# First attention: the mask is added by VectorE inside its pass for the maximum, and the five orders of work are new

**Trace summary.** The page is one execution under the profiler, slowest core; times in us unless marked ns, Lnnn a source line. Parts: engine busy times, 40 slices in busy tenths (PEclk is TensorE's granted clock), DMA queues, the critical chain, the costliest instruction groups (busy, mean ns, idle before and its releaser), DMA issues. The chain is left out here.

```text
span 3069.2 us, 60378 instructions
## 1 busy us (share of the span) xinstructions
PE 2724.8 (89%) x20578; PEld 2415.7 (79%) x20578; DVE 2044.3 (67%) x5302; ACT 1430.0 (47%) x3028; POOL 1000.7 (33%) x906
## 2 busy tenths in 40 slices
PE   7999999958999999997799999999858899679997
PEld 6998898847888888886688888888847688577886
DVE  6777777637777777774577777777647355484554
ACT  5666676624555555553355555555426111062111
POOL 2222222224333333331343333333224333263332
PEclk8999999969999999998799999999979899889998
DMA  1011110022222222222222222222234101041100
GB/s 64 26 31 34 35 34 31 23 92 71 80 64 68 82 63 69 78 67 76 73 73 72 68 75 67 67 80 63 66 108 137 60 28 35 30 132 38 42 28 21
DMA packets 222985, 188.10 MB, mean 61 GB/s; under 512 B 22356, under 2 KB 204504, under 8 KB 221912
## 3 DMA queue, kind: packets, MB, share of 16 engines
q1 hardware_dynamic: 203224, 174.42, 17.7%
q10 hardware_dynamic: 19584, 11.35, 1.2%
HBM read 89.95 MB, written 44.04 MB: 44 GB/s over the span
## 5 line engine op out<-in xcount | busy, mean ns | idle before, releaser
L1292 ACT ACTIVATE b_sb_probs<-b_sb_probs,b_sb_neg_top,b_sb_r_norm 128x256 f32<-128x256 f32 x512 | 265.7, 590 | 155.4 <-DVE b_sb_neg_top L1400 154.4
L1212 POOL TENSOR_TENSOR b_sb_r_norm<-b_sb_squares,b_sb_power 128x8 f32<-128x8 f32 x64 | 105.0, 1641 | 705.6 <-DVE b_sb_squares L1359 705.6
L2166 ACT ACTIVATE c_sb_kern_hi<-c_sb_kern 128x512 fp32r<-128x512 f32 x128 | 80.8, 632 | 428.3 <-DVE c_sb_kern L2186 428.3
L2143 POOL TENSOR_TENSOR c_sb_kern_lo<-c_sb_kern,c_sb_kern_hi 128x512 fp32r<-128x512 f32 x128 | 166.7, 1303 | 312.9 <-ACT c_sb_kern_hi L2166 312.9
L118 PE MATMUL psum<-b_sb_fT_lo,b_sb_w_hi 128*128 128x256 f32 x768 | 229.6, 299 | 27.9 <-DVE b_sb_fT_lo L1462 27.9
L2182 DVE SCALAR_TENSOR_TENSOR c_sb_kern<-psum,cu_bias 128x512 f32<-128x512 f32 x128 | 88.4, 691 | 246.4 <-PE psum L120 246.3
L1393 DVE CUSTOM_DVE_ANT_0 b_sb_probs<-psum,b_sb_mask_now 128x256 f32<-128x256 f32 x512 | 196.6, 421 | 64.5 <-PE psum L1539 57.7
L120 PE MATMUL psum<-b_sb_fT_hi,b_sb_w_hi 128*128 128x256 f32 x768 | 218.5, 285 | 0.0
L119 PE MATMUL psum<-b_sb_fT_hi,b_sb_w_lo 128*128 128x256 f32 x768 | 217.8, 284 | 0.0
L1329 ACT ACTIVATE b_sb_gate<-psum,b_sb_b 128x256 f32<-128x256 f32 x192 | 90.6, 474 | 271.8 <-PE psum L120 271.7
L118 PE MATMUL psum<-c_sb_kern_lo,cu_v_hi 128*128 128x512 f32 x512 | 206.9, 404 | 2.9 <-POOL c_sb_kern_lo L2143 2.9
(11 more groups left out here) (309 smaller groups left out, 9014.1 us busy)
## 6 DMA issues: line engine op xcount, KB each, us to landing
b_sb_v_prev<-b_sb_v_now SPq DMA_DIRECT2D x64, 260.0 KB, 2.3
b_sb_kT_hi<-b_sb_kT_hi SPq DMA_DIRECT2D x64, 256.0 KB, 2.5
b_sb_kT_lo<-b_sb_kT_lo SPq DMA_DIRECT2D x64, 256.0 KB, 2.6
Y<-b_sb_y SPq DMA_DIRECT2D x128, 128.0 KB, 1.7
b_sb_res<-Y SPq DMA_DIRECT2D x64, 128.0 KB, 2.2
b_sb_h_in<-Y ACTq DMA_DIRECT2D x128, 64.0 KB, 1.8
b_sb_x_f<-Y SPq DMA_DIRECT2D x128, 64.0 KB, 1.9
b_sb_res_f<-Y SPq DMA_DIRECT2D x64, 128.0 KB, 2.1
```

What stands on the lines that cost most here:

```text
L1212: pool.tensor_tensor(r, s, p, ALU.pow).then_inc(r_ready[b], 1)
L1292: ins = act.activation(probs[b][:, n, :], probs[b][:, n, :], ACT.Exp, bias=neg_top[b][:, n:n + 1], scale=r_norm[b][:, h:h + 1])
L2143: pool.tensor_tensor(kern_lo[n][:], kern[n][:], kern_hi[n][:].bitcast(F32), ALU.subtract)\
```

**Old kernel.**

- time, median of 3 runs: 3072.92 us (3065.4 to 3076.16)
- the profiled execution, its time and span: 3070.95 us, 3069.2 us
- mean granted TensorE clock (1 is full speed): 0.949
- busy in the whole span: PE 89%, DVE 67%, ACT 47%, POOL 33%
- first layer, busy in the 540 us from 60 to 600 us: PE 518.8, DVE 403.9, ACT 370.3, POOL 144.0 us
- instructions: 60378

**Task.**

```python
q, k = _rope(q), _rope(k)                       # k, v repeated to 16 heads
scores = jnp.einsum('bhqd,bhkd->bhqk', q, k) / jnp.sqrt(jnp.float32(HD))
valid = (col <= row) & (row - col < WINDOW)     # WINDOW = 64
scores = jnp.where(valid, scores, jnp.float32(-1000000000.0))
attn = jax.nn.softmax(scores, axis=-1)
out = jnp.einsum('bhqk,bhkd->bhqd', attn, v)
x = x + (out @ Wo + bo)
h2 = _layernorm(x, g2, b2)
return x + jax.nn.gelu(h2 @ Wf1 + bf1, approximate=False) @ Wf2 + bf2
```

**Modification.** TensorE no longer writes the mask: the first of the two products that make a head's scores starts its columns anew. VectorE goes over each head's 128 columns in one fused instruction that adds the mask, writes the masked scores to `probs` in SBUF and keeps their maximum, four such instructions a bank in place of one maximum over the bank; the bank is free after them. ScalarE takes the exponentials in place in SBUF and no longer gives the bank back. The rounded identity, the two tiles of the mask repeated four times, and their set-up are gone. The lists of all five engines are new; TensorE's shifts span 0 to -2 where they spanned 0 to -3.

```diff
@@ -219,28 +219,26 @@
     both = range(BATCH)
 
     order = {
-        "sp": [("vshift", 1, -2), ("vshift", 0, -2), ("load", 0, 0), ("moments_y", 0, -4), ("load_r", 0, -2),
-               ("finish", 0, -5), ("values", 0, -2), ("values", 1, -2), ("load", 1, 0), ("consts", 0, 0)],
-        "dve": [("norm_f", 0, -3), ("finish", 0, -5), ("down", 0, -4), ("turn_p", 0, -2), ("moments", 1, -1),
-               ("scores2", 1, -2), ("norm", 0, -1), ("setup_a", 0, -1), ("turn_f", 0, -3), ("values", 0, -2),
-               ("down", 1, -4), ("turn_p", 1, -2), ("norm", 1, -1), ("turn_h", 0, -1), ("moments_y", 0, -4),
-               ("values", 1, -2), ("turn_h", 1, -1), ("rope", 0, -1), ("gelu", 0, -3), ("rope", 1, -1), ("gelu", 1, -3),
-               ("parts", 0, -1), ("out", 0, -2), ("parts", 1, -1), ("setup_f", 0, -1), ("out", 1, -2), ("moments_f", 0, -2),
-               ("moments", 0, 0), ("scores", 0, -1), ("gelu", 2, -3), ("gelu", 3, -3), ("scores2", 0, -1), ("scores", 1, -1)],
-        "pe": [("up", 3, -3), ("turn_qk", 0, -1), ("turn_qk", 1, -1), ("setup_f", 0, -1), ("scores", 0, -1),
-               ("scores2", 0, -1), ("scores", 1, -1), ("down", 0, -3), ("turn_p", 0, -1), ("turn_p2", 0, -1),
-               ("turn_f", 0, -2), ("scores2", 1, -1), ("values", 0, -1), ("turn_p", 1, -1), ("down", 1, -3),
-               ("turn_p2", 1, -1), ("up", 0, -2), ("turn_h", 0, 0), ("setup_a", 0, 0), ("values", 1, -1), ("turn_h", 1, 0),
-               ("project", 0, 0), ("turn_o", 0, -1), ("up", 1, -2), ("project", 1, 0), ("turn_o", 1, -1), ("up", 2, -2),
-               ("out", 0, -1), ("out", 1, -1)],
-        "act": [("turn_o", 1, -2), ("gelu", 2, -3), ("parts", 1, -1), ("setup_f", 0, -1), ("turn_qk", 0, -1),
-               ("turn_qk", 1, -1), ("gelu", 3, -3), ("scores", 0, -1), ("scores2", 0, -1), ("scores", 1, -1),
-               ("turn_p2", 0, -1), ("turn_f", 0, -2), ("scores2", 1, -1), ("turn_p2", 1, -1), ("turn_h", 0, 0),
-               ("gelu", 0, -2), ("turn_h", 1, 0), ("rope", 0, 0), ("turn_o", 0, -1), ("gelu", 1, -2), ("rope", 1, 0),
-               ("parts", 0, 0)],
-        "pool": [("with_bias", 1, -2), ("norm_f", 0, -3), ("moments_y", 0, -4), ("rope", 0, -1), ("parts", 0, -1),
-                ("rope", 1, -1), ("parts", 1, -1), ("moments_f", 0, -2), ("moments", 0, 0), ("scores2", 1, -1),
-                ("with_bias", 0, -1), ("scores2", 0, -1), ("moments", 1, 0)],
+        "sp": [("load", 1, -1), ("consts", 0, -1), ("finish", 0, -5), ("values", 1, -3), ("load_r", 0, -3),
+               ("vshift", 1, -2), ("vshift", 0, -2), ("moments_y", 0, -4), ("load", 0, 0), ("values", 0, -2)],
+        "dve": [("parts", 1, -2), ("setup_f", 0, -2), ("norm_f", 0, -3), ("down", 0, -4), ("scores", 0, -2),
+               ("scores2", 0, -2), ("scores", 1, -2), ("norm", 0, -1), ("setup_a", 0, -1), ("turn_f", 0, -3),
+               ("turn_p", 0, -2), ("down", 1, -4), ("scores2", 1, -2), ("turn_h", 0, -1), ("values", 0, -2), ("norm", 1, -1),
+               ("turn_p", 1, -2), ("moments_y", 0, -4), ("gelu", 0, -3), ("rope", 0, -1), ("finish", 0, -4),
+               ("turn_h", 1, -1), ("moments", 0, 0), ("gelu", 1, -3), ("values", 1, -2), ("gelu", 2, -3), ("moments", 1, 0),
+               ("parts", 0, -1), ("rope", 1, -1), ("gelu", 3, -3), ("out", 0, -2), ("out", 1, -2), ("moments_f", 0, -2)],
+        "pe": [("up", 0, -2), ("turn_h", 0, 0), ("setup_a", 0, 0), ("values", 0, -1), ("turn_p", 1, -1), ("up", 1, -2),
+               ("project", 0, 0), ("turn_p2", 1, -1), ("turn_o", 0, -1), ("turn_h", 1, 0), ("up", 2, -2), ("values", 1, -1),
+               ("up", 3, -2), ("project", 1, 0), ("turn_o", 1, -1), ("out", 0, -1), ("out", 1, -1), ("turn_qk", 0, 0),
+               ("down", 0, -2), ("scores", 0, 0), ("turn_qk", 1, 0), ("setup_f", 0, 0), ("scores2", 0, 0), ("turn_f", 0, -1),
+               ("scores", 1, 0), ("down", 1, -2), ("turn_p", 0, 0), ("turn_p2", 0, 0), ("scores2", 1, 0)],
+        "act": [("gelu", 1, -3), ("turn_o", 0, -2), ("parts", 0, -1), ("gelu", 2, -3), ("gelu", 3, -3), ("turn_o", 1, -2),
+               ("rope", 1, -1), ("turn_qk", 0, -1), ("parts", 1, -1), ("setup_f", 0, -1), ("turn_qk", 1, -1),
+               ("scores", 0, -1), ("scores2", 0, -1), ("turn_f", 0, -2), ("turn_p2", 0, -1), ("scores", 1, -1),
+               ("turn_h", 0, 0), ("scores2", 1, -1), ("gelu", 0, -2), ("rope", 0, 0), ("turn_p2", 1, -1), ("turn_h", 1, 0)],
+        "pool": [("parts", 1, -1), ("with_bias", 0, -1), ("moments_f", 0, -2), ("with_bias", 1, -1), ("moments", 0, 0),
+                ("scores2", 0, -1), ("scores2", 1, -1), ("moments", 1, 0), ("moments_y", 0, -3), ("rope", 0, 0),
+                ("norm_f", 0, -2), ("parts", 0, 0), ("rope", 1, 0)],
     }
     halves = {"scores": (0, 2), "scores2": (1, 3)}
     fc = A_FC
@@ -251,7 +249,6 @@
             return ctx.enter_context(nc.sbuf_tensor("a1_" + n, shape, dt))
 
         ident = sb("ident", [P, P])
-        ident_r = sb("ident_r", [P, P], F32R)
         e0 = sb("e0", [P, P], F32R)
         ones = sb("ones", [P, P])
         zero = sb("zero", [1, D])
@@ -268,7 +265,6 @@
         bo = sb("bo", [P, D])
         rope = sb("rope", [P, NT, 2, A_HD])
         mask = sb("mask", [P, 2, P])
-        mask4 = [sb(f"mask4{k}", [P, 4, P], F32R) for k in range(2)]
         w1 = sb("w1", [P, KC, fc * P])
         w1_hi = sb("w1_hi", [P, KC, fc * P], F32R)
         w1_lo = sb("w1_lo", [P, KC, fc * P], F32R)
@@ -336,10 +332,10 @@
         def each(n):
             return [sem(f"a1_{n}{b}") for b in both]
 
-        (gb_in, wqkv_in, consts_in, wo_in, ffn_in, consts_ready, rows_ready, w_hi_ready, w_ready, b_full, b_ready, mask_ready,
+        (gb_in, wqkv_in, consts_in, wo_in, ffn_in, consts_ready, rows_ready, w_hi_ready, w_ready, b_full, b_ready,
          f_hi_done, f_split, f_bias_full, f_bias_done, zeroed) = (sem(f"a1_{n}") for n in (
              "gb_in", "wqkv_in", "consts_in", "wo_in", "ffn_in", "consts_ready", "rows_ready", "w_hi_ready", "w_ready",
-             "b_full", "b_ready", "mask_ready", "f_hi_done", "f_split", "f_bias_full", "f_bias_done", "zeroed"))
+             "b_full", "b_ready", "f_hi_done", "f_split", "f_bias_full", "f_bias_done", "zeroed"))
         x_loaded, var_ready, rstd_ready, xn_ready, xb_ready, h_hi_ready = (
             each(n) for n in ("x_loaded", "var_ready", "rstd_ready", "xn_ready", "xb_ready", "h_hi_ready"))
         turned, rope_ready, hi_ready, parts_ready, v_ready, v_moved, v_shifted, k_moved = (
@@ -535,11 +531,9 @@
                     act.wait_ge(top_ready[ms[0]][b], 2 * t + n + 1)
                     for j in range(4):
                         h = 4 * m + j
-                        ins = act.activation(probs[b][:, h, :], main.out(t, (f"s{m}", b), 512)[:, j * P:(j + 1) * P], ACT.Exp,
+                        ins = act.activation(probs[b][:, h, :], probs[b][:, h, :], ACT.Exp,
                                              bias=neg_top[b][:, h:h + 1], scale=float(A_HD) ** -0.5)
-                    main.read(t, ins, (f"s{m}", b))
-                    main.wait_drained(act, t, (f"s{m}", b))
-                    act.sem_inc(p_ready[ms[0]][b], 1)
+                    ins.then_inc(p_ready[ms[0]][b], 1)
 
             def scores(t, b):
                 exps(t, b, halves["scores"])
@@ -603,10 +597,7 @@
                 dve.tensor_copy(b_hi[:], bqkv[:]).then_inc(b_ready, 1)
                 dve.wait_ge(b_ready, 2)
                 dve.tensor_tensor(b_lo[:], bqkv[:], b_hi[:].bitcast(F32), ALU.subtract).then_inc(b_ready, 1)
-                dve.tensor_copy(ident_r[:], ident[:]).then_inc(mask_ready, 1)
                 dve.wait_ge(consts_in, 64)
-                for k in range(2):
-                    dve.tensor_copy(mask4[k][:], mask[:, k:k + 1, :].broadcast_to([P, 4, P])).then_inc(mask_ready, 1)
 
             def setup_f(t, _):
                 if t > 0:
@@ -674,8 +665,14 @@
             def tops(t, b, ms):
                 for m in ms:
                     main.wait_full(dve, t, (f"s{m}", b))
-                    own.link(dve.tensor_reduce(top[b][:, 4 * m:4 * m + 4],
-                                                  main.out(t, (f"s{m}", b), 512).rearrange("p (j k) -> p j k", j=4), AX.X, ALU.max))
+                    for j in range(4):
+                        h = 4 * m + j
+                        ins = dve.tensor_tensor_reduce(
+                            out=probs[b][:, h, :], in0=main.out(t, (f"s{m}", b), 512)[:, j * P:(j + 1) * P],
+                            in1=mask[:, min(t, 1), :], scale=1.0, scalar=-3.0e38,
+                            op0=ALU.add, op1=ALU.max, accum_out=top[b][:, h:h + 1])
+                    main.read(t, ins, (f"s{m}", b))
+                    main.wait_drained(dve, t, (f"s{m}", b))
                     dve.tensor_scalar(neg_top[b][:, 4 * m:4 * m + 4], top[b][:, 4 * m:4 * m + 4], -float(A_HD) ** -0.5, None,
                                       ALU.mult).then_inc(top_ready[ms[0]][b], 1)
 
@@ -827,13 +824,8 @@
```

(7 more changed lines are left out.)

**Forecast.** The prediction took TensorE to bound the first layer: 40 us saved there, about a quarter kept because VectorE, nearly full, causes waits, so 10 us in all and 3062 us, between 3028 and 3102.

**Effect.** Faster: a run takes 1.5% less time than it did.

| | before | after |
|---|---|---|
| time, median | 3071.7 us (4 runs, 3065.4 to 3076.16) | 3024.46 us (4 runs, 3020.57 to 3028.31) |
| ratio after to before, 95% interval | | 0.9848 (0.9824 to 0.9871) |
| span of the profiled execution | 3069.2 us | 3026.5 us |
| mean granted TensorE clock | 0.949 | 0.953 |
| last normalisation of the first layer (`y_out`) starts at | 635.3 us | 588.2 us |

The account below looks back on a forecast made before the run.

Parts of the forecast that it names:

- TensorE bounds the layer: First layer, about 620 us: of 60 us TensorE is busy for 57, VectorE for 45, ScalarE for 41.
- 0.31 us a product: TensorE's stream, first layer: each of 128 mask products removed saves about 0.31 us, 2.5 us a step, 40 us in all.
- the price of VectorE's pass: First layer: four passes with their reads take about 1.5 us, 0.8 us more per bank, 104 us in all.
- the term: First layer: VectorE's waits now land on the step, leaving TensorE about a quarter of its saving, 10 us in all.
- a VectorE that sets the pace: First layer: a step takes 38.5 us, 17 us more in all, 3090 us; chance of slower 0.34.
- the range (3028 us): Whole kernel: the time was expected between 3028 and 3102 us; 3028 us is the lower end.
- the return of the bank: TensorE's scores, first layer: bank free before the exponentials, so they lose a wait of 15.4 us; named as a saving.

**Why the prediction was right in its sign and wrong in its size.**

**The main cause of the measured 47 us** is that a bank of scores comes free after VectorE's pass and no longer after ScalarE's exponentials. With the mask added by VectorE, TensorE's products gone and the old lists kept, but the bank given back after the exponentials, the kernel took 3078.69 us, no less than the 3071.6 us of the kernel before; with the early return added it took 3042.86 us (the kernel before took 3067.17 us beside it), and with the new lists 3024.46 us. Under the old lists the early return was thus worth 36 us by these medians, 30 us by the ratios to the kernel before. Taking it away from the final kernel made that 3228.81 us.

The freed time of TensorE is the other large part: putting the 128 mask products back into the final kernel made it 3052.49 us, 28 us more, and the 0.5% that this kernel still gains on the one before is what early return and new lists bring without it. Under the old lists and with the late return the freed time brought nothing, since TensorE then waited 26.7 us for VectorE's remainder of the GELU (`mid_lo`, an operand of the feed-forward products), in 500 us of the layer, where it had waited 3.8 us before, which is about what the products had cost; with the new lists it paid even with the late return (3252.32 us with the products and 3228.81 us without). These parts overlap and don't add up: each is what a part is worth with the others in place, and how much of the 47 us falls to each depends on the order in which they are taken.

**Right: TensorE bounds the layer, and what leaves its stream shortens the step.** The prediction took 0.31 us a product from a pair of records, 40 us in all. Measured were 0.21 us a product in the step and 28 us in all: the pair's 0.63 us held about 0.2 us that pass ahead of the scores without the products too (two products put back set the start of the scores 0.47 us later). In the comparison of the two traces, over 14 steps: 112 products at 0.21 us are 24 us, idle time of TensorE fell by 7 us, and the clock gave back about 6 us ((1 - 0.96) x 513.5 less (1 - 0.97) x 473.1). By this estimate, in which the rounding of the two shares leaves the last term some 5 us either way, that is 37 of the 40.4 us by which these steps shrank.

**Wrong, and the step that failed: the price of VectorE's pass.** The prediction said that four passes with their accumulator reads take about 1.5 us, 0.8 us more a bank, 6.5 us a step and 104 us in all, so that VectorE goes from 28 to about 34.5 us a step and gives back three quarters of what TensorE saves. It added mean records, 292 and 83 ns. They overlap: a pass follows the last after 0.21 us and the read runs under the next pass, so a bank takes 1.04 us against 0.80 us before, 0.24 us more and not 0.8, and VectorE went from 27.5 to 29.0 us a step. The row of the same instruction in the later layer had a hint of it: 196.6 us busy in 512 passes are 384 ns each, less than the mean record of 421 ns. On the two records the Trainium skill agrees: "VectorE: DVE Perf Modes", section "Two Vector instructions with no wait between them", says that an operation that also writes out its accumulator is two instructions, the operation and a read of the accumulator, each of which is judged for itself as to whether it has to wait for those before it. On their overlap, "Perfetto Trace Analysis", section "Optimizing Scalar/DVE Operations", says of the fixed overhead of an instruction's data access that its profiled latency is about twice the time for which the engine is busy, since the write-acknowledgement half overlaps with the next instruction; the trace agrees as to the overlap, with a record of 285 ns against a pace of 0.21 us.

**Right, though the term was too small: VectorE's load would have landed on the step.** When VectorE was given 5 us more a step, to 34.0 us, the step grew by 3.7 us and the kernel took 3091.79 us, 67 us more than the changed kernel, where the prediction had VectorE give back 30 us. That is 30 us above the forecast of 3062 us for such a load and close to the 3090 us named for a VectorE that sets the pace. Had the pass cost what was forecast, the kernel would probably have become slower, so the right sign was in part luck. The time fell below the range (3028 us) by the mis-sized pass and by the return of the bank, which the sum left out: with the whole 40 us of the products and nothing given back it would have come to 3033 us.

**Underrated: the return of the bank.** The prediction named the early return and the 15.4 us of waits ahead of the mask products, and left them out of the sum without a reason. They were worth more than their rows: under the old lists the late return cost 33 us in 14 steps, 13.8 us as idle time and, by the estimate from the granted clock, 0.92 against 0.95, about 17 us as a lower clock. In most of these stretches of 14 steps TensorE's mean granted clock is lower where it waits more: 0.97 with 11.8 us idle, 0.96 with 18.8, 0.95 with 30.8, 0.92 with 44.6, 0.82 with 109 us. But the sum of the waits does not settle it: with more work for VectorE it sat idle for 53.0 us at 0.95, in more and on the whole shorter waits (41 of them made up 37.3 us). What starts a single drop was not separated.

**Not weighed: the new lists.** By themselves, with mask and return as before, they took 3252.32 us; on top of the early return they brought the time from 3042.86 to 3024.46 us, while TensorE's waits for VectorE's remainder of the GELU fell from 27.9 to 10.8 us in 14 steps. They are not a gain of their own but an order that needs the shorter hold of the banks.

**What to carry to other kernels.**

Price a run of like instructions by their pace, from start to start in a timeline or by busy time over count, not by the sum of mean records; where an instruction has a tail that runs under the next one, the sum is too high (here 1.5 us a bank for the passes and their reads, which with the negated maximum took 1.04 us). When buffers rotate, ask who gives one back and how long after it was filled: moving the last read to the engine that reads first can be worth more than the work that the move saves, and an order of work searched for the shorter hold can be useless, or much worse, without it. Waits of TensorE can cost twice, once as idle time and once as a lower clock.

**What was not expected of the hardware.**

A normalisation by VectorE from SBUF to SBUF takes about 0.41 us at 128x256 when GpSimd is still (403 to 415 ns for `y_out` before), and up to 1.44 us beside GpSimd, though some that meet it take no longer. In the changed kernel `y_out` has a mean record of 1095 ns (407 before), and `xh` and `xn`, which met GpSimd before (730 and 849 ns), take 410 and 408 ns. VectorE's and GpSimd's timelines of one meeting, after:

```profile
317.91 2.23 DVE L761 TENSOR_SCALAR a_y_out<-a_total,a_mv_y,a_rstd_y 128x256 f32<-128x256 f32 x2 [0.22 <-DVE a_q_sin L649]
...
320.06 0.41 DVE L634 TENSOR_TENSOR a_hT_lo<-psum,a_hT_hi 128x256 fp32r<-128x256 f32 x1
```

```profile
317.83 0.88 POOL L439 TENSOR_TENSOR a_q_cos<-a_q_cos,a_q_sin 128x320 f32<-128x320 f32 x1 [0.91 <-DVEq L652]
318.66 1.32 POOL L465 TENSOR_TENSOR a_res<-a_res_in,a_b 128x512 f32<-128x512 f32 x1
```

The two normalisations take 2.23 us and end at 320.14 us, just after GpSimd's second sum (318.66 to 319.98). The Trainium skill, "SBUF — State Buffer", section "Who interferes with whom", states that VectorE in a two-port mode, which `tensor_scalar` can enter, and GpSimd block each other for a whole instruction; the trace agrees in this meeting. The new lists moved this meeting from `xh` and `xn` (together 24.4 us less in the run) to `y_out` (22.1 us more) and `xn_f` (5.7 more, with a mean of 584 ns where it had 410), so it has next to no part in the result.

ScalarE's exponentials take 392 ns from SBUF where they took 368 ns from PSUM, 155.0 against 146.1 us in all; ScalarE is no limit here, and the 9 us did not show.
